# A scan stage with products of 64 stationary columns, and the decay of the carried state on GpSimd

## The diff under test

The heads' products and the product of own rows are each made in two halves of 64 stationary columns, for the upper and the lower 64 rows of the output. The state product is made for the lower 64 rows alone. The decay of the carried state moves from VectorE (64 rows) to GpSimd (all 128 rows), where it stands between the add of the block before and the scaling of the next block.

```diff
--- before.py
+++ after.py
@@ -920,7 +920,7 @@
                         wait(pe, S("states_done"), states_before(q))
                         if c == 2:
                             wait(pe, S("own_copied"), b + 1)
-                        pe.matmul(b_cs[:, 0:INNER], XH[q % 3][:, 192:320], XW[q % 2][:, :], start=True, stop=True)\
+                        pe.matmul(b_cs[lower, 0:INNER], XH[q % 3][:, 256:320], XW[q % 2][:, :], start=True, stop=True)\
                           .then_inc(S("state_products"), 1)
                     wait(pe, S("y_summed"), q - 1)
                     if c:
@@ -929,8 +929,9 @@
                                   start=True, stop=True)
                     pe.wait_ge(S("m_ready"), q + 1)
                     for h in range(HEADS):
-                        mm = pe.matmul(bank[:, HD * h:HD * h + HD], ES[q % 4][:, h, :], XDT[q % 2][:, HD * h:HD * h + HD],
-                                       start=True, stop=True)
+                        for rows in (upper, lower):
+                            mm = pe.matmul(bank[rows, HD * h:HD * h + HD], ES[q % 4][:, h, rows],
+                                           XDT[q % 2][:, HD * h:HD * h + HD], start=True, stop=True)
                     mm.then_inc(S("outputs"), 1)
 
                 def turn_y(q):
@@ -967,9 +968,10 @@
                         pe.wait_ge(S("decays"), 3)
                     else:
                         pe.wait_ge(S("states_done"), (T - 1) * b + 2)
-                    for s in range(T):
-                        mm = pe.matmul(b_cs[:, INNER:INNER + OWN], m.L[:, s, t * P:(t + 1) * P],
-                                       m.RT[:, s, k - 1, :], start=(s == 0), stop=(s == T - 1))
+                    for rows in (upper, lower):
+                        for s in range(T):
+                            mm = pe.matmul(b_cs[rows, INNER:INNER + OWN], m.L[:, s, t * P + rows.start:t * P + rows.stop],
+                                           m.RT[:, s, k - 1, :], start=(s == 0), stop=(s == T - 1))
                     mm.then_inc(S("own_product"), 1)
 
                 def turn_cum():
@@ -1187,6 +1189,14 @@
                     pool.tensor_tensor(heads(XD[q % 3][:, :]), xh, m.DH[:, :].unsqueeze(2).broadcast_to([P, HEADS, HD]),
                                        ALU.mult).then_inc(S("x_scaled"), 2 if last else 1)
 
+                def decay(q):
+
+                    b, c = place(q)
+                    pool.wait_ge(S("states_done"), states_before(q))
+                    wait(pool, S("outputs"), T * (b - 1) + c + 2)
+                    pool.tensor_tensor(heads(SS[c][:, :]), heads(SS[c - 1][:, :]), over_heads(m.CD, q),
+                                       ALU.mult).then_inc(S("decayed"), 1)
+
                 def add_off(q):
 
                     if q % T == 0 or q >= LATE:
@@ -1220,6 +1230,8 @@
                     b, c = place(q)
                     if 1 <= q <= Q:
                         add_off(q - 1)
+                    if c in (1, 2) and q < Q:
+                        decay(q)
                     scale(q + 1)
                     if 1 <= q <= Q:
                         gate(q - 1)
@@ -1263,14 +1275,6 @@
                     es = ES[q % 4][:, :, :]
                     dve.tensor_tensor(es, es, XH[q % 3][:, 320:448].unsqueeze(1).broadcast_to([P, HEADS, P]),
                                       ALU.mult).then_inc(S("m_ready"), 1)
-
-                def decay(q):
-
-                    b, c = place(q)
-                    dve.wait_ge(S("states_done"), states_before(q))
-                    wait(dve, S("outputs"), T * (b - 1) + c + 2)
-                    dve.tensor_tensor(heads(SS[c][lower, :]), heads(SS[c - 1][lower, :]), over_heads(m.CD, q, first=STATE),
-                                      ALU.mult).then_inc(S("decayed"), 1)
 
                 def state(q):
 
@@ -1370,8 +1374,6 @@
                     weigh(q + 1)
                     if 1 <= q <= Q:
                         sum_y(q - 1)
-                    if c in (1, 2) and q < Q:
-                        decay(q)
                     if c and q < Q:
                         decay_off(q)
                     if c < T - 1 and q < Q:
```

## What the kernel has to compute

```python
def mamba2_block(x, W_in, conv_w, conv_b, dt_bias, A_log, D, norm_w, W_out, W_lin, b_lin):
    ...                       # 16 x 512 tokens; CHUNK = 128, NHEADS = 4, HEADDIM = 64, D_STATE = 64
    Y_diag = jnp.einsum('bcln,bcsn,bhcls,bcshp->bclhp', Cc, Bc, Lmat, xdt)
    decay_states = jnp.exp(A_cum[..., -1:] - A_cum)
    states = jnp.einsum('bcln,bhcl,bclhp->bchpn', Bc, decay_states, xdt)
    chunk_decay = jnp.exp(A_cum[..., -1])
    def step(h, inp):
        s, d = inp
        return (h * d[..., None, None] + s, h)
    _, prevs = jax.lax.scan(step, ...)
    Y_off = jnp.einsum('bcln,bchpn,bhcl->bclhp', Cc, prevs, jnp.exp(A_cum))
    Y = (Y_diag + Y_off + xh * D[:, None]).reshape(Bsz, L, D_INNER)
    Y = Y * jax.nn.silu(z)
    ...                       # RMS norm, W_out, W_lin
def euler_step(h, _):
    ax = jnp.einsum('nm,bmd->bnd', adj_mx, h)
    ...
```

## The kernel as it stood

| | |
|---|---|
| time, median of 3 runs | 690.73 us (690.72 to 692.6) |
| profiled execution | 690.53 us, span 688.8 us on the slowest core (682.4 to 688.8) |
| TensorE (PE) busy | 601.8 us, 87% |
| VectorE (DVE) busy | 544.1 us, 79% |
| ScalarE (ACT) busy | 460.7 us, 67% |
| GpSimd (POOL) busy | 396.3 us, 58% |

### One profiled run, no edit

How to read it: one execution, slowest core, us unless ns; L and a number is a source line. 1 busy time by engine, 2 the same in 40 slices (tenths; PEclk the granted TensorE clock), 3 DMA queues, 4 the chain that set the end, 5 groups by cost and what they waited for, 6 DMA issues and landing times. The chain is left out here.

```text
span 688.8 us, 14256 instructions; the slowest of 8 cores (682.4 to 688.8 us)
## 1 busy us (share of the span) xinstructions
PE 601.8 (87%) x4183; PEld 514.0 (75%) x4183; DVE 544.1 (79%) x1566; ACT 460.7 (67%) x944; POOL 396.3 (58%) x553
## 2 busy tenths in 40 slices
PE   2569999999875889999999999999997979987984
PEld 2458898888864778888888888888884657876662
DVE  4356988897867688999999999999977667624896
ACT  1079878888828778888888898888853223305572
POOL 2623544642331468788888888888895633301452
PEclk9989999999976899999999999999998989997898
DMA  7640000000000000000000000000000000000001
GB/s 189 171 104 1 2 2 1 2 2 1 1 1 26 12 2 11 10 12 10 11 12 11 11 11 11 11 11 10 10 1 2 0 1 1 1 0 1 1 1 30
DMA packets 21292, 12.27 MB, mean 18 GB/s; under 512 B 5048, under 2 KB 19360, under 8 KB 21216
## 3 DMA queue, kind: packets, MB, share of 16 engines
q1 hardware_dynamic: 19584, 11.10, 6.4%
q10 hardware_dynamic: 1632, 0.27, 0.2%
HBM read 8.47 MB, written 0.79 MB: 13 GB/s over the span
## 5 line engine op out<-in xcount | busy, mean ns | idle before, releaser
L1252 DVE SCALAR_TENSOR_TENSOR mb_conv<-mb_b_proj,conv_w,mb_conv 128x511 f32<-128x511 f32 (+1 forms) x141 | 104.2, 743 | 6.5 <-ACT mb_conv L1043 3.9
L583 PE MATMUL gat_b_o<-gat_wh,gat_probs_t 128*128 128x128 f32 x512 | 71.1, 283 | 6.2 <-ACT gat_probs_t L675 6.2
L1204 POOL TENSOR_TENSOR mb_y_gated<-mb_y,mb_z 128x256 f32<-128x256 f32 x64 | 53.3, 833 | 34.8 <-DVE mb_y L1307 34.8
L583 PEld LDWEIGHTS gat_b_o<-gat_wh,gat_probs_t 128*128 128x128 f32 x512 | 64.1, 196 | 8.0 <-ACT gat_probs_t L675 7.4
L932 PEld LDWEIGHTS mb_b_y<-mb_xdt,mb_seg_exp 128*128 128x128 f32 x512 | 67.4, 192 | 3.4
L932 PE MATMUL mb_b_y<-mb_xdt,mb_seg_exp 128*128 128x64 f32 x512 | 64.0, 268 | 0.0
L1264 DVE TENSOR_TENSOR mb_seg_exp<-mb_seg_exp,mb_xh 128x512 f32<-128x512 f32 x64 | 55.6, 869 | 5.3 <-ACT mb_seg_exp L1076 5.3
L1183 POOL TENSOR_TENSOR mb_xdt<-mb_xh,dt 128x256 f32<-128x256 f32 x64 | 41.1, 643 | 22.3 <-ACT mb_xh L1088 16.6
L1187 POOL TENSOR_TENSOR mb_xd<-mb_xh,d_wide 128x256 f32<-128x256 f32 x64 | 52.1, 813 | 0.0
L1076 ACT ACTIVATE mb_seg_exp<-mb_b_seg 128x512 f32<-128x512 f32 x64 | 38.3, 599 | 16.9 <-PE mb_b_seg L897 15.9
L1774 ACT ACTIVATE ode_z_turned<-ode_b_z 128x512 f32<-128x512 f32 x16 | 9.6, 598 | 56.1 <-PE ode_b_z L91 56.1
(11 more groups left out here) (340 smaller groups left out, 1952.1 us busy)
## 6 DMA issues: line engine op xcount, KB each, us to landing
X<-in_x SPq DMA_DIRECT2D x16, 256.0 KB, 6.9
mb_ct<-mb_xbc SPq DMA_DIRECT2D x16, 128.0 KB, 2.2
seg_rows_in<-cum_rows SPq DMA_DIRECT2D x128, 2.0 KB
adj<-in_adj SPq DMA_DIRECT2D x4, 256.0 KB, 6.2
w<-in_L_ffn_W SPq DMA_DIRECT2D x2, 512.0 KB
seg_rows_in<-cum_rows SPq DMA_DIRECT2D x64, 4.0 KB
w<-in_L_ffn_Wo SPq DMA_DIRECT2D x1, 512.0 KB
out<-ex_out SPq DMA_DIRECT2D x2, 256.0 KB, 2.3
```

The source lines that it names most:

```text
L583: mm = pe.matmul(b_o[u][:, t * P:(t + 1) * P], PT[t % 2][:, s, :], WH[b % RING][:, s, 0:128], start=(s == 0), stop=(s == T - 1))
L1204: pool.tensor_tensor(YG[q % 2][:, 0:INNER], Y[q % 2][:, :], ZS[b % 2][:, c, :], ALU.mult).then_inc(S("y_ready"), 1)
L1252: op = dve.scalar_tensor_tensor(out=dst, in0=bank_of(b, k)[:, 0:N - back], scalar=m.CW[:, g, 3 - back:4 - back], in1=dst, op0=ALU.mult, op ...
```

## Timing with the edit

Change in run time: -1.5%.

The changed kernel takes 680.5 us (median of 4 runs, 679.65 to 681.3) against 690.73 us in the same session: ratio 0.9847, 95% interval 0.9825 to 0.987, so 1.5% faster. The profiled execution took 679.65 us, with a span of 677.9 us on the slowest core.

The account below looks back on a forecast made before the run. The prediction took TensorE and VectorE to set the scan's pace together. TensorE saving 12 us less about 10 and VectorE 13.5, with GpSimd's queue growing, it counted some 5 us as gain: 686 us, range 676 to 700.

Parts of the forecast that it names:

- VectorE's relief: Scan, VectorE: two decays of 422 ns fewer per batch, 0.84 us, 13.5 us over sixteen batches.
- near-zero sum on TensorE: Scan, TensorE: 12 us saved by narrow products, less about 10 for changes between 128 and 64 stationary columns.
- some 5 us: Whole scan: the part of the engines' savings counted as gain, since in-order queues hand work round in a ring.
- no single engine waits long: Scan, 40 us stretch: TensorE busy 38.81, VectorE 38.32, GpSimd 33.92; TensorE and VectorE set the pace together.
- three terms: TensorE: heads save 0.13 us per block, own rows 0.21 per batch; width changes cost about 10 us in all.
- the narrow form: TensorE, products with 64 stationary columns: 43 ns per instruction, saving 0.7 us per batch, 12 us in all.
- changes of width: TensorE, switches between 128 and 64 stationary columns: 14 per batch, each charged about a third of 0.17 us.
- 36.6: GpSimd in the scan: two products of about 611 ns added per batch, busy about 36.6 of 40 us, not full.
- The feared other side: TensorE drains 0.17 us per width change, 2.4 us per batch against 0.7 saved: 704 us; slower by over 0.3%, chance 0.28.

## Looking back

### Why the prediction came out half right

**The main cause of the measured 10.2 us is the decay's move off VectorE, and most of it acts through the latency of one instruction.** With the decay alone on GpSimd, and all products as they were, the kernel took 679.44 us (ratio to the kernel before 0.9843); the whole change took 680.5 us (0.9847). Before the change, VectorE did decay, y_off and state sum in this order, and once per batch TensorE stood still for the sum, for 0.50 us, before own rows' product. The step there fell from 1.11 to 0.54 us. The step with a second wait, for GpSimd's gate (its product of y with z) in front of the transposes of y, fell from 1.04 to 0.78 us. Part of this came back: 0.16 us at the next step, where the projection now waits for VectorE, and 0.14 us in the narrow products' steps. With smaller changes, the sum is a batch of 17.91 us in place of 18.50: 9.4 of the 10.2 us in sixteen batches. Swapping y_off and the state sum on VectorE, which changes no engine's work, took the kernel to 683.26 us (0.9899), 6.75 us less: two thirds of the gain. With the swap the decay still stands ahead of the sum; with the decay gone, the step to own rows' product is another 0.19 us shorter (0.72 to 0.53), which in fifteen batches is 2.9 of the 3 to 4 us between that swap and the move.

**Direction: right.** The prediction gave 686 us, 676 to 700, faster with 0.55. The time lies in the range, but the gain is 10.2 us where 4.7 were forecast.

**The step that failed: what VectorE's relief is worth.** The prediction took 13.5 us of busy time off VectorE, set it beside a near-zero sum on TensorE, and counted "some 5 us" of it because the queues hand work round in a ring. It gave no row for these 5 us, and it said that no single engine waits long. But the wait that carries most of the gain was in the rows it quoted: TensorE sat idle 0.50 us before own rows' product, until the state sum. That times 15 or 16 batches is 7.5 to 8 us, and the decay, of 0.42 us, stood ahead of that sum in the same queue. The relief of VectorE, which it named, was the right mechanism; this term was too small by about half, since the decay's move alone took 10.8 us off, and its size had to be read from the wait and not from busy shares. VectorE was busy 38.75 of 40 us in the kernel with the swap, more than the 38.32 before, and that kernel is 1.0% faster.

**Narrow columns: three terms mis-sized, and their sum stayed near zero by luck.** The prediction took 12 us off TensorE for the narrow form and charged about 10 for changes of width (a third of 0.17 us at 224 changes, as it set out to charge, would be 12.7). The savings: it put sixteen narrow instructions at 43 ns each, from a product whose instructions stay on one column half for eight in a row. Alternating halves they take (0.69 - 0.22) / 15 = 31 ns, so the heads' step is 0.61 us in place of 0.84, 0.23 saved and not 0.13. A row that the prediction quoted for another purpose showed this already: sixteen narrow weight loads of the attention stage, by turns, in 0.55 us, which is what the heads' sixteen loads take after the change. With the heads' instructions grouped by half the step is 0.90 us, longer than the 0.84 of the wide form, and the kernel takes 693.25 us. Own rows' product, whose instructions are grouped, was to save 0.21 us per batch; its step went from 0.92 to 0.90. The changes of width cost more than charged: state product to carried-state product 0.58 us for 0.43, carried-state product to heads 0.53 to 0.63 for 0.43, into the state product 0.31 for 0.23, output product to its successor 0.47 for 0.42. In a block with all three products these add 0.15 + 0.20 + 0.08 + 0.05 = 0.48 us against the 0.23 saved. In the block without a carried state, where state product and heads are both narrow, the step from the state product to the instruction after the heads falls from 1.27 to 1.05 us. Over a batch TensorE's steps become about 0.14 us longer, 2 us in all, where about 2 us less was forecast. The Trainium skill, "TensorEngine Tiling (Array Packing)", Key Properties, says that a change of tiling mode drains TensorE; the longer steps agree with that, 0.05 to 0.20 us at each. The same section of the Trainium skill says that different tiles can load and multiply in parallel; that agrees with 31 ns by turns against about 50 on one half, where the whole block steps by 0.61 and 0.90 us.

**A small further TensorE gain would not have arrived, a loss does.** The narrow products alone took the kernel before to 686.52 us (0.9943), but beside the moved decay they add nothing. With the state product wide again, TensorE was busy 38.96 of 40 us instead of 40.00, and the time stayed at 679.42 us: TensorE waited for GpSimd's gate (0.5 us per batch) and for VectorE. With the heads grouped by half, TensorE needs 0.82 us more per batch, and practically all of it, 13 us, reached the end. So in the changed kernel TensorE's own order sets the pace, 17.91 us per batch, and the other two engines' queues stand right behind it, at 17.89. Where the decay is on GpSimd, that engine was busy 38.07 to 38.08 us of one stretch of 40 us at this pace, and 35.29 with the heads grouped, where the pace is slower; over 300 to 480 us of the changed kernel it also waited almost 1 us in each batch for VectorE's sum of y. The prediction put it at 36.6: it added 2.7 us to 33.92, but the pace rose too (a batch of 17.91 us in place of 18.50 turns 36.6 into 37.8), and the scaling of the next block now meets VectorE's masking of the weights more often (mean 610 ns before, 742 after, while that masking fell from 886 to 797). Why the narrow products alone save 3.7 us although TensorE's own steps are longer: the wait of 0.50 us for GpSimd's gate is gone in that kernel, and the step that held it fell from 1.04 to 0.79 us. That gives a batch of 18.36 us, 2.2 of the 3.7 us; about 1.4 us more fall in the first batch, which no run divides.

**The feared other side.** A full 0.17 us per change of width on TensorE, and 704 us, did not come. The price per change was real (0.05 to 0.20 us at a step), but larger savings in the heads met most of it, and two waits of TensorE vanished.

### What to carry to other kernels

When two engines look full, don't price a moved instruction by its busy time: look for the wait in which one of them stands still, count how far the move brings the releasing instruction forward, times how often, and then look for the next wait, which can take part of it back. Then try the cheap thing first: here a swap of two independent instructions on VectorE gave two thirds of what moving work to another engine gave. Before splitting a product into column halves, count the changes of width around it, and issue the halves by turns: here grouped halves were slower than the undivided product (0.90 against 0.84 us).

### What the runs showed of the hardware

In these kernels two halves of 64 stationary columns gain only when instructions on one half stand next to instructions on the other. Sixteen float32 instructions, each with 128 x 64 weights and 64 moving columns, step by 0.61 us with what follows when each head's upper half (two instructions) is followed by its lower half, and by 0.90 us when eight of one half come before eight of the other; own rows' product, grouped like that, also takes 0.90. That the halves overlap is the reading that fits these steps; the trace shows starts, not the array's inside.

A weight load after a change of width starts late. In the changed kernel these rows stand among the waits of 300 to 480 us, and no such row stands there for the kernel before:

```profile
PEld mb_b_y L933 <- issue: 10.3, 31, 0.3
...
PEld mb_b_y L928 <- issue: 7.7, 20, 0.4
...
PEld mb_b_cs L923 <- issue: 3.4, 20, 0.2
```

L933 is the heads' load, L928 the carried state's, L923 the state product's. L933 waits 31 times in about 40 blocks: in the blocks without a carried state the heads follow a product that is narrow too, and there is no gap. What the stream of matmuls loses at each change is smaller than these gaps of the loads, 0.05 to 0.20 us.

GpSimd pays when its instruction starts beside VectorE's multiply of two SBUF operands. The scaling L1185 took 1.13 us beside it and 0.61 us without, with the same shape, as the timeline of the kernel after shows; of its 64 instances, 13 took 1.06 to 1.13 us, each beside that multiply, and the rest 0.60 to 0.63:

```profile
385.02 0.68 DVE L1276 TENSOR_TENSOR mb_seg_exp<-mb_seg_exp,mb_xh 128x512 f32<-128x512 f32 x1
385.04 1.13 POOL L1185 TENSOR_TENSOR mb_xdt<-mb_xh,dt 128x256 f32<-128x256 f32 x1
...
388.61 0.61 POOL L1185 TENSOR_TENSOR mb_xdt<-mb_xh,dt 128x256 f32<-128x256 f32 x1
```

The Trainium skill, "SBUF — State Buffer", the section on SBUF's two separate sides, states that an instruction of VectorE with two SBUF inputs and one of GpSimd that reads SBUF lock each other out for a whole instruction. The 0.52 us that L1185 lost is less than the 0.68 us of the multiply it met, which is consistent with waiting for most of it.
